# Both ends of a four-sequence token/state-space/FFN tower reordered: sine waves before a field's copy, broadcasts of B spread over the last fields, the next-to-last FFN ranked on VectorE, the last FFN's gelus split

**Profile.** The page is one execution under the profiler, slowest core; times in us unless marked ns, Lnnn a source line. Parts: engine busy times, 40 slices in busy tenths (PEclk is TensorE's granted clock), DMA queues, the critical chain, the costliest instruction groups (busy, mean ns, idle before and its releaser), DMA issues.

```text
span 406.2 us, 3845 instructions
## 1 busy us (share of the span) xinstructions
PE 318.0 (78%) x963; PEld 91.4 (23%) x964; DVE 358.7 (88%) x476; ACT 310.2 (76%) x412; POOL 212.3 (52%) x175
## 2 busy tenths in 40 slices
PE   0869649597995999799788698659797797798575
PEld 0523213122231322122212112111122122123131
DVE  3999999999975949999999999989999977999324
ACT  1499995999979466697896885997965959596931
POOL 6000000003410348769878788679779879699311
PEclk9999959979997899989999999988898899999988
DMA  8300000000028147256165183282371471100001
GB/s 274 109 2 0 0 1 0 0 2 0 1 34 192 32 90 202 52 116 163 47 141 133 44 189 97 50 209 53 60 204 48 93 173 44 41 0 0 13 0 27
DMA packets 16501, 29.81 MB, mean 73 GB/s; under 512 B 3232, under 2 KB 3232, under 8 KB 16224
## 3 DMA queue, kind: packets, MB, share of 16 engines
q1 hardware_dynamic: 16480, 29.58, 30.0%
HBM read 3.88 MB, written 0.52 MB: 11 GB/s over the span
## 4 chain that ended last, share of the span: by engine, by line
DVE 41%; PE 19%; ACT 18%; issue 15%; POOL 2%; DMA 2%; DVEq 0%; SPq 0%; ACTq 0%; POOLq 0%
DVE turn L947 21%; PE bank L742 9%; PE bank L607 6%; DVE turn L966 4%; DVE turn L933 4%; DVE env L957 3%; ACT turn L1046 3%; DVE turn L974 2%; ACT bank L1173 2%; DMA ids_sb<-ids 2%; PE bank L730 2%; POOL env L1281 2%; ACT L1094 1%; ACT env L1038 1%; DVE hot L802 1%
## 5 line engine op out<-in xcount | busy, mean ns | idle before, releaser
L947 DVE TENSOR_TENSOR_SCAN turn<-bank,turn 128x512 f32<-128x512 f32 x128 | 154.1, 1205 | 9.8 <-ACT bank L1173 9.7
L1173 ACT ACTIVATE bank<-xd,neg_A 128x512 f32<-128x512 f32 x112 | 75.2, 684 | 29.1 <-DVE turn L947 28.7
L1281 POOL TENSOR_TENSOR env<-turn,env 128x512 f32<-128x512 f32 x63 | 79.2, 1268 | 16.7 <-DVE turn L947 12.0
L742 PE MATMUL bank<-env,amps 128*64 128x512 f32 x128 | 64.2, 659 | 9.3 <-DVE amps L864 5.6
L933 DVE TENSOR_TENSOR turn<-bank,amps 128x512 f32<-128x512 f32 x96 | 63.1, 659 | 0.0
L1281 POOL TENSOR_TENSOR turn<-turn,amps 128x512 f32<-128x512 f32 x32 | 40.6, 1269 | 40.0 <-PE bank L742 22.5
L1240 POOL TENSOR_TENSOR xn<-hot,first_split 64x512 f32<-64x512 f32 x4 | 7.7, 1934 | 89.9 <-ACT first_split L1074 89.9
L1281 POOL TENSOR_TENSOR turn<-turn,env 128x512 f32<-128x512 f32 x32 | 40.5, 1267 | 13.0 <-issue 5.1
L1038 ACT ACTIVATE env<-xd,neg_half 128x512 f32<-128x512 f32 x64 | 40.8, 711 | 7.2 <-PE bank L742 3.9
L957 DVE TENSOR_TENSOR env<-env,turn 128x2048 f32<-128x2048 f32 x16 | 36.1, 2283 | 6.8 <-ACT turn L1046 6.8
L607 PE MATMUL bank<-env,w_sb 128*128 128x512 f32 (+1 forms) x50 | 27.2, 651 | 18.3 <-ACT env L1084 9.1
(11 more groups left out here) (185 smaller groups left out, 459.9 us busy)
## 6 DMA issues: line engine op xcount, KB each, us to landing
env<-hid SPq DMA_DIRECT2D x96, 64.0 KB, 2.0
xd<-turn SPq DMA_DIRECT2D x24, 256.0 KB, 4.7
amps<-turn SPq DMA_DIRECT2D x24, 256.0 KB, 4.6
amps<-hid SPq DMA_DIRECT2D x32, 64.0 KB, 2.6
first_rest<-turn SPq DMA_DIRECT2D x8, 256.0 KB, 4.7
ids_sb<-ids SPq DMA_DIRECT2D x1, 1024.0 KB, 7.7
pos_sb<-pos SPq DMA_DIRECT2D x1, 1024.0 KB, 12.8
xd<-first_rest SPq DMA_DIRECT2D x4, 256.0 KB, 4.9
```

The costliest lines, as they stand in the source:

```text
L742: last = mm(field_ps[b % 2][0:D, :], amps[:, j, s, :], env[:, j % RE, s, :], start=t == 0 and s == 0, stop=t == ST - 1 and s == SCALES - 1)
L947: v_.tensor_tensor_scan(state[c % RS], decay[c % RD][:, :], drive[c % RC], 0.0, ALU.mult, ALU.add).then_inc(s_state, 1)
L1173: act(decay[c % RD][:, :], dt_rep[k % RP], ACT.Exp, scale=neg_A[:, v // BATCH, p:p + 1]).then_inc(s_decay, 1)
L1281: tt(hc[c % RH], state[c % RS], c_rep[k % RW], ALU.mult).then_inc(s_hc, 1)
```

**Old kernel.**

| | us |
|---|---|
| time, median of 2 runs | 409.56 (408.5 to 410.61) |
| the profiled execution's own time | 408.09 |
| its span | 406.2 |
| busy: VectorE / TensorE / ScalarE / GpSimd | 358.7 / 318.0 / 310.2 / 212.3 |
| first scan starts; last scan ends | 136.88; 376.81 |
| first scans of the core start at | 136.88, 138.59, 140.30, 142.01, 146.51, 151.09, 152.81, 154.53 |
| one ScalarE table load | 1.28 |
| sine of one tile, four in a row | 7.31 |
| VectorE's comparisons for the last sequence | 394.69 to 397.80 |
| routing of the last sequence: matmuls; copy; transposes; column copy | 392.14; 393.30; 394.04; 394.48 |
| last VectorE addition ends | 403.02 |

**Computes.**

```python
# token part: per (batch b, token s) a wave packet over 512 positions, summed over tokens
basis_total += exp(-0.5*z*z) * cos(phase + TWO_PI*z) * amp_scale * scale_weights[s]**2   # 4 scales
semantic_field = einsum('bsp,bsd->bpd', basis_total, amps)                              # "field", 4 x 512 x 64
# attention part: two state-space passes (f, then b over the flipped y), plus a gelu conv
xi, z = split(x @ in_w.T + in_b); xi = silu(xi)
proj = xi @ xp_w.T + xp_b; dt = softplus(proj[:DI] + dt_b); Bm, Cm = the rest of proj
h = h * exp(dt * A) + dt * Bm * xt ;  y = einsum('bhpn,bhn->bhp', h, Ct)                # scan over 512 steps
out = (y + xi * D_skip) * silu(z) @ out_w.T + out_b
# FFN part: only the 255 tokens with the largest routing weight of each sequence are updated
weights = x @ wr + br ;  _, idx = top_k(weights, 256) ;  sel_idx = idx[:, :255]
y = (gelu(sel @ w1 + b1) @ w2 + b2) * weights[sel]
return processed + x
```

**Change tried.** In the token part, ScalarE takes the sines of tiles 12 to 15 before it copies out field 2, takes the plan's slots 10 and 11 before it copies out field 1, and has its envelopes 12 to 15 and slots 12 and 14 in another order. TensorE broadcasts the second quarter of B after tile 13 and no longer after tile 11. Field 3 is copied out in slot 3 of unit 0 and no longer in slot 1. For unit 1, all of the projections behind `silu` come three slots later. At the end, unit 6's FFN is ranked by VectorE's comparisons behind the last scan, and its `ffn_down` and `ffn_out` come in slots 4 and 5 and no longer in slot 10 of unit 8; the last FFN's two halves of `ffn_up` and gelu are steps of their own, with the table load ahead of them.

```diff
+    front_second = ((0, "silu"), *((k + 3, name) for k, name in front[1:]))
@@ last_start
-                  (4, "ln3_rstd"), (5, "ln3_out"), (6, "ffn_route"), (6, "residual"), (7, "ffn_route_copy"),
-                  (8, "ffn_col"), (8, "ffn_col_copy"), *((9, f"ffn_rank{t}") for t in range(ST)), (9, "ffn_up"), (9, "ffn_gelu"),
+                  (4, "ln3_rstd"), (5, "ln3_out"), (6, "ffn_route"), (6, "residual"), (7, "ffn_up_a"), (7, "ffn_route_copy"),
+                  (7, "ffn_table"), (8, "ffn_col"), (8, "ffn_col_copy"), (8, "ffn_gelu_a"),
+                  *((9, f"ffn_rank{t}") for t in range(ST)), (9, "ffn_up_b"), (9, "ffn_gelu_b"),
                   (11, "ffn_rank_sum"), (11, "ffn_mask"), (12, "ffn_down"), (12, "ffn_out"))
@@ ffn_before
-                  (-1, "ffn_gelu"), (0, "ffn_sign0"), (0, "ffn_sign1"), (0, "ffn_square0"), (0, "ffn_sign2"), (0, "ffn_sign3"),
-                  (0, "ffn_square1"), (0, "ffn_ties"), (3, "ffn_rank_sum"), (3, "ffn_mask"), (10, "ffn_down"), (10, "ffn_out"))
+                  (-1, "ffn_gelu"), *((0, f"ffn_rank{t}") for t in range(ST)),
+                  (3, "ffn_rank_sum"), (3, "ffn_mask"), (4, "ffn_down"), (5, "ffn_out"))
@@ plan
-            steps(v + 1, v, 0, *front)
+            steps(v + 1, v, 0, *(front if v else front_second))
@@ TOKEN_ORDER
-    + run("wave", 9, 10, 11) + run("slot", 7) + run("field_out", 1) + run("slot", 10, 11)
-    + run("envelope", 12) + run("slot", 12) + run("envelope", 13) + run("slot", 14) + run("envelope", 14, 15)
-    + run("field_out", 2) + run("wave", 12, 13, 14, 15))
+    + run("wave", 9, 10, 11) + run("slot", 7, 10, 11) + run("field_out", 1)
+    + run("envelope", 12, 13) + run("slot", 12) + run("envelope", 14) + run("slot", 14) + run("envelope", 15)
+    + run("wave", 12, 13, 14, 15) + run("field_out", 2))
@@
-SPREAD_AT = 11
+SPREAD_AT = (11, 13)
@@ TensorE, small
-                elif name == "ffn_rank_sum" and v == UNITS - 1:
-                    pe.wait_ge(S["rankbits"], ST)
+                elif name == "ffn_rank_sum" and v >= UNITS - 2:
+                    pe.wait_ge(S["rankbits"], ST * (v - UNITS + 3))
...
+                elif name in ("ffn_up_a", "ffn_up_b"):
+                    i = "ab".index(name[-1])
+                    fill(f"up{i}", v, 128, [(w64k("ffn_w1")[:, i * 128:(i + 1) * 128], xn_all[:, b, 1:SEQ + 1])])
@@ TensorE, tiles
-                if j == SPREAD_AT:
+                if j == SPREAD_AT[0]:
+                    spread_B(0)
+                if j == SPREAD_AT[1]:
                     pe.wait_ge(s_h1, BATCH - 1)
-                    for k in range(2):
-                        spread_B(k)
+                    spread_B(1)
@@ VectorE
-                    bound = CAP - 0.5 if v == UNITS - 1 else 2 * CAP - 1.0
+                    bound = CAP - 0.5 if v >= UNITS - 2 else 2 * CAP - 1.0
...
                         evacuated(ve, "wc", v)
+                        ve.wait_ge(s_state, UNITS * P_DIM)
+                        evacuated(ve, "rank", v - 1)
@@ ScalarE
+                elif name == "ffn_table":
+                    nc.scalar.preload_act_table_set("gelu_apprx_tanh_and_others")
+                elif name in ("ffn_gelu_a", "ffn_gelu_b"):
+                    i = "ab".index(name[-1])
+                    ps, ev = read(f"up{i}", v)
+                    act(ffh(v)[i], ps[:, :], ACT.Gelu_apprx_tanh, bias=w128c("ffn_b1", i)).then_inc(ev, 1)
...
-                    if v < UNITS - 1:
-                        nc.scalar.preload_act_table_set("natural_log_exp_and_others")
+                    nc.scalar.preload_act_table_set("natural_log_exp_and_others")
...
-                    if c == 1:
+                    if c == 3:
                         field_out(BATCH - 1)
```

More of the change, by code:

```diff
@@ L207 @@
                 "conv": ["cv"], "ffn_route": ["w"], "ffn_col": ["wc"], "ffn_rank_sum": ["rank"],
-                "ffn_up": ["up0", "up1"], "ffn_down": ["y"]}
+                "ffn_up": ["up0", "up1"], "ffn_up_a": ["up0"], "ffn_up_b": ["up1"], "ffn_down": ["y"]}
 def number_fills():
```

**Forecast.** VectorE was taken to set the pace between the borders, a scan each 1.71 us, so gains come at the two ends: front about 5.2 us plus end about 3, together 8.2 us, giving 401.4 us, between 398.6 and 405.0.

**After the run.** Run time went down by 3.2%.

The changed kernel takes 396.35 us (median of 11 runs, 393.72 to 397.92) against 408.3 us (median of 10, 406.71 to 412.63): ratio 0.968, 95% interval 0.9638 to 0.9723, faster by 11.95 us. The profiled executions span 394.8 and 406.2 us.

A forecast was written before the change was run, and what follows sets the result against it.

The forecast's parts named there:

- its front: Border before the first scans: earlier sines 2.0 us, unstalled scans 4 and 5 5.5, less 2.3, about 5.2 us gained.
- The end: Behind the last scan: earlier ln3_out and the freed place, less ffn_down's delay and the table load, about 3 us gained.
- Sines ahead of field 2's copy: Front: ScalarE's 1.39 us wait and 0.59 us copy leave the path; first scan about 2.0 us earlier.
- Scans 4 and 5 no longer wait: Front: decays 4 and 5 go ahead of field 3's copy, removing waits of 2.71 and 2.77 us; 5.5 us.
- I expect scan 8 to wait a good 2 us: Front: softplus, now in slot 6, still finds ScalarE late and holds scan 8; 2.3 us taken off.
- a late softplus: Front: unit 1's softplus with two table loads, deferred to slot 6, makes scan 8 wait; 2.3 us subtracted.
- 144.3 us: Front: TensorE's last 16.69 us of fields plus about 1 us broadcast of B end there instead of 145.3.
- Unit 0's gate: Product of unit 0's scan output with `silu(z)`; the prediction gave it no term.
- ln3_out: End: VectorE's comparisons (3.1 us) and a shorter rank sum let it end near 388.3 instead of 392.1.
- Unit 6's `ffn_down` delayed the routing: End: ffn_down (1.90 us) stands before the routing matmuls, costing 0.6 us at full clock, more at half.
- the table load ahead of the column copy: End: the load now stands before the column copy in the queue and costs 0.8 us.
- the freed place before the last rank sum: End: the place freed ahead of the last rank sum gives 0.9 us.

**Why the prediction was too small.**

The time was forecast at 401.4 us, between 398.6 and 405.0, as a gain of 8.2 us on 409.56; it is 396.35 us, a gain of 11.95 on 408.3 (ratio 0.968, 0.9638 to 0.9723). So 1.3 us of the 5.0 us between forecast and time is the starting value, a median of only two executions, and 3.75 us is the gain. The main cause of the gain is the front border: with the front alone changed the kernel took 398.84 us against 407.41, 8.6 us less, and with the end alone 404.3 us, 3.1 less. The mechanism was right at both borders; the front was mis-sized. The forecast added its front up to 5.2 us; in the two traces it gave 6.8 us, up to the end of the last scan. The end gave 3.0 us, as forecast, and the part behind the last VectorE addition 0.45 us more.

- **Sines ahead of field 2's copy: forecast 2.0 us, and 2.0 it is.** From VectorE's first step on the ids to the first scan it took 127.47 us before and 125.4 to 125.5 in the changed kernel and in three variants with its front; a fourth took 124.42, for a reason that was not found.
- **Scans 4 and 5 no longer wait: forecast 5.5 us, right.** Waits of 2.71 and 2.77 us are gone. Two orders do it together. With unit 1's projections alone put back, one wait of 4.27 us came back at scan 5; with field 3's copy alone put back into slot 1, 1.13 us at scan 4 (with TensorE at the full clock).
- **"I expect scan 8 to wait a good 2 us": this is the step that failed.** The sum took 2.3 us off for a late softplus. Scans 8 and 9 together waited 1.66 us in the changed kernel's trace and 0.20 us in that of the front alone. The forecast had TensorE end its fields at 144.3 us, by adding the broadcast of B to 16.69 us of matmuls measured partly at the lower of its two clocks (granted clock 0.58 from 126 to 134 us, where 1.00 is the full one). That is 9.4 us behind the forecast's first scan. In the changed order TensorE idles 3.0 us before those fields instead of 3.7, the granted clock of that stretch was 0.79, the matmuls took 15.8 us, and field 3 ended 8.5 us behind the first scan; with the front alone changed it was 2.6 us, 1.00, 14.1 us and 6.8 us. A duration at a lowered clock was carried over as if it were the work's own. It cost the forecast 0.6 us in the changed kernel's trace and 2.1 us with the front alone changed.
- **Unit 0's gate was put at nothing.** In the kernel before, VectorE waited 0.71 us for TensorE there, and no longer does. The wait goes with TensorE's clock, not with how late the fields end. In the five kernels with unit 1's projections in their old slots TensorE idles 2.19 us ahead of four projection matmuls. In four of them the granted clock behind that was 0.72 to 0.76, and VectorE waited 0.68 to 0.74 us; in the fifth, the kernel before with eight extra matmuls, the fields ended as late as before, the clock was 1.00, and VectorE did not wait. With the projections deferred TensorE idles 0.70 us there, and in none of four kernels does VectorE wait.
- **The clock was not the whole of it.** The kernel before with four extra matmuls in TensorE's gap ran the same fields in 13.95 us at clock 1.00, yet scan 5 still waited 2.74 us and the time fell only from 408.06 to 405.29 us (ratio 0.9948, 0.9894 to 1.0002). The order of ScalarE's queue has to change as well.
- **The end: forecast about 3 us, measured 3.1, in part by luck.** Its terms were off both ways. ln3_out (the last layer norm's output, which the last routing needs) ended 10.4 us behind the last scan instead of 15.3, 4.9 us where 3.8 was forecast. Part of it is the clock of unit 6's rank sum: 0.66 in the kernel before (386 to 391 us), full in the changed one. With unit 6 ranked by ScalarE again but its sum at the full clock, ln3_out ended 13.6 us behind the last scan, 1.7 less than before with no help from the new order. Unit 6's `ffn_down` delayed the routing by 0.3 us (0.6 forecast), the table load ahead of the column copy cost the 0.8 us forecast, and the freed place before the last rank sum gave 0.7 (0.9 forecast). Not counted at all: the last rank sum and the last `ffn_down` ran partly at half clock and took 1.5 us more. With unit 6 ranked by ScalarE again and only the gelus split, the stretch from the last scan to the last addition was 26.6 us against 26.2 before and 23.2 changed, so the split gelus gained nothing by themselves there, and the end's gain hangs on moving unit 6's ranks and `ffn_down`. The moved ranks without the split gelus were not tried.
- The table load is what the Trainium skill gives in "ScalarE: Activation LUTs", "What ACT_TABLE_LOAD costs", about 1,283 ns. The Trainium skill's page adds a drain of about 1,380 ns to each switch; this trace does not show one: the load starts at 381.46, right behind the routing copy (380.76, 0.69 us), and the column copy starts at 382.76, 1.30 us later.

What stays open: how far the clock of the last fields follows from their shorter idle time. Kernels with the same order up to there showed 0.79 and 1.00. One profile each does not say how often either comes, and that alone moves scans 8 and 9 by 1.5 us. Of the 3.75 us by which the gain beat its forecast, the late softplus (0.6), unit 0's gate (0.7) and the part behind the last VectorE addition (0.45) are found in the traces; 1.15 us between the two profiled executions is chance, the faster landing of the input loads, and the rest of under 1 us is not assigned.

**What to carry to other kernels.**

When engines work through fixed queues, a copy that waits for another engine blocks everything behind it: put it behind the work that is ready, and spread the long steps (here two table loads around one softplus) so that no two of them fall into the slack of one ring. Before a duration is carried over into a new order, read the granted clock of its stretch; matmuls behind an idle gap may be twice as long as they need be, and moving the gap can change them. And when a table load is moved ahead, look at which small step of the same queue now stands behind it: here it cost 0.8 us, as much as the freed place (0.7 us) had given.

**What the runs showed of the hardware that was not expected.**

The same matmuls in the same order ran at either clock from one kernel to the next, and this moves the time in steps that nobody changed. The largest case is VectorE's wait for TensorE at one addition in the core, here in the kernel before, in the changed one, and in the one with field 3's copy back in slot 1:

```profile
329.34 0.74 DVE L883 SCALAR_TENSOR_TENSOR h<-bank,w_sb,h 64x512 f32<-64x512 f32 x1 [2.12 <-PE bank L607]
...
321.39 0.74 DVE L889 SCALAR_TENSOR_TENSOR h<-bank,w_sb,h 64x512 f32<-64x512 f32 x1 [2.15 <-PE bank L609]
...
319.88 0.74 DVE L889 SCALAR_TENSOR_TENSOR h<-bank,w_sb,h 64x512 f32<-64x512 f32 x1 [0.50 <-PE bank L609]
```

The granted clock just ahead was 0.66, 0.66 and 1.00 (321 to 326, 313 to 318 and 313 to 318 us). The stretch from scan 10 to the last scan took 216.18 us in the changed kernel and 214.54 us in the third, 1.64 us less, nearly all of it here.

At the very end the changed kernel's 512-column bfloat16 matmuls of the rank sum ran at half clock, those of unit 6 ten microseconds earlier at full:

```profile
376.68 0.38 PE L675 MATMUL bank<-turn,weights 128*64 128x512 bf16 x1
376.89 0.22 PE L676 MATMUL bank<-turn,weights 128*64 128x128 bf16 x1
...
386.13 0.63 PE L675 MATMUL bank<-turn,weights 128*64 128x512 bf16 x1 [1.44 <-DVE turn L913]
386.56 0.31 PE L676 MATMUL bank<-turn,weights 128*64 128x128 bf16 x1
```

Start to start it is 0.21 us in one and 0.43 us in the other, the engine's 2.4 and 1.2 GHz. That agrees with the Trainium skill, "TensorE: Matmul & The Clock Gate", "Wait — 56ns, not 53.3ns?", which gives 215.7 and 426.7 ns for 512 columns. TensorE's last wait before the first was 0.58 us long; ahead of the second it had waited 1.59 and 1.44 us. That this is the reason is not shown.

The input loads, which no kernel changed, landed at different times: VectorE's first step on the ids began between 8.26 and 9.41 us in these traces. A difference of a microsecond between two profiled spans need not be in the changed part at all.
